# Masked products of two of each four heads kept in PSUM, and GpSimd's subtractions in 256-column pieces

**Profiler page.** How to read it: one execution, slowest core, us unless ns; L and a number is a source line. 1 busy time by engine, 2 the same in 40 slices (tenths; PEclk the granted TensorE clock), 3 DMA queues, 4 the chain that set the end, 5 groups by cost and what they waited for, 6 DMA issues and landing times.

```text
span 288.8 us, 4549 instructions; the slowest of 8 cores (283.2 to 288.8 us)
## 1 busy us (share of the span) xinstructions
PE 244.6 (85%) x1656; PEld 194.8 (67%) x1656; DVE 201.7 (70%) x401; ACT 159.3 (55%) x349; POOL 105.6 (37%) x98
## 2 busy tenths in 40 slices
PE   0477999568898879996689499989997999999996
PEld 0455987445566548893466366758886999879795
DVE  2998455999597915868996998825897567644232
ACT  2570761578778952542697659955561446462320
POOL 0384399950101082096703901190061404060000
PEclk9997989997999979899799999999997988999999
DMA  6984634325000024013130040004029363100002
GB/s 163 353 252 116 284 143 160 135 84 136 0 2 2 1 74 148 0 20 128 23 159 2 1 148 0 0 3 145 2 79 252 106 237 124 79 0 0 2 0 73
DMA packets 5205, 26.26 MB, mean 91 GB/s; under 512 B 704, under 2 KB 960, under 8 KB 2496
## 3 DMA queue, kind: packets, MB, share of 16 engines
q1 hardware_dynamic: 5184, 25.98, 27.6%
HBM read 25.46 MB, written 0.52 MB: 90 GB/s over the span
## 4 chain that ended last, share of the span: by engine, by line
PE 66%; DVE 19%; issue 8%; ACT 3%; DMA 2%; SPq 0%; DVEq 0%; ACTq 0%
PE ps L834 14%; PE ps L820 12%; PE ps L1000 7%; PE ps L1011 7%; PE ps L886 6%; PE ps L911 6%; DVE tile L628 4%; PE ps L875 4%; DVE tile L636 3%; DVE w L691 3%; PE ps L969 3%; DVE w L686 2%; PE ps L1051 2%; PE ps L1063 2%; DMA xh<-in_x 2%
## 5 line engine op out<-in xcount | busy, mean ns | idle before, releaser
L289 POOL TENSOR_TENSOR w<-staged,w 128x512 fp32r<-128x512 f32 x50 | 71.1, 1452 | 70.9 <-ACT w L391 60.8
L437 ACT ACTIVATE tile<-tile,least 128x512 f32<-128x512 f32 x64 | 46.1, 723 | 25.7 <-DVE least L636 25.7
L636 DVE CUSTOM_DVE_ANT_0 tile<-tile,away 128x512 f32<-128x512 f32 x64 | 52.0, 831 | 0.0
L628 DVE SCALAR_TENSOR_TENSOR tile<-ps,mask 128x512 f32<-128x512 f32 x64 | 42.4, 684 | 7.9 <-PE ps L875 7.9
L886 PE MATMUL ps<-ident,tile 128*128 128x128 f32 x256 | 38.8, 283 | 7.3 <-ACT pT L450 7.3
L450 ACT ACTIVATE pT<-ps 128x512 f32<-128x512 f32 x64 | 37.0, 594 | 11.1 <-PE ps L886 10.7
L886 PEld LDWEIGHTS ps<-ident,tile 128*128 128x128 f32 x256 | 29.3, 142 | 20.3 <-ACT tile L437 8.9
L820 PE MATMUL ps<-enc,w 128*128 128x512 f32 x96 | 31.2, 434 | 4.3 <-DVE keys L586 2.8
L391 ACT ACTIVATE w<-staged 128x512 fp32r<-128x512 f32 x52 | 28.3, 620 | 5.9 <-PE ps L834 3.2
L691 DVE TENSOR_TENSOR w<-staged,w 128x512 fp32r<-128x512 f32 x30 | 26.0, 912 | 4.0 <-ACT w L391 3.9
L1000 PEld LDWEIGHTS ps<-xT,w 128*128 128x128 f32 x192 | 25.8, 199 | 4.5 <-DVE hT L752 3.0
(11 more groups left out here) (84 smaller groups left out, 347.9 us busy)
## 6 DMA issues: line engine op xcount, KB each, us to landing
staged<-in_weights SPq DMA_DIRECT2D x20, 1024.0 KB, 5.5
staged<-in_enc SPq DMA_DIRECT2D x1, 1024.0 KB, 4.8
bias_out<-in_rows SPq DMA_DIRECT2D x3, 256.0 KB, 6.6
xr<-in_x SPq DMA_DIRECT2D x2, 256.0 KB, 4.1
xh<-in_x SPq DMA_DIRECT2D x2, 256.0 KB, 5.4
bias_v<-in_rows SPq DMA_DIRECT2D x2, 256.0 KB, 10.1
mask<-in_mask_self SPq DMA_DIRECT2D x1, 512.0 KB, 5.8
mask<-in_mask_cross SPq DMA_DIRECT2D x1, 512.0 KB, 3.1
```

What stands on the lines that cost most here:

```text
L289: pool.tensor_tensor(block_part(n, LO)[:, c], staged[:, n % STAGES, c], block_part(n, HI)[:, c].bitcast(F32), ALU.subtract).then_inc(w_lo[ ...
L437: act.activation(tile[:, u % TILES], tile[:, u % TILES], ACT.Exp, scale=-1.0, bias=least[:, u % TILES:u % TILES + 1], accum_out=rowsum[:, ...
L628: dve.scalar_tensor_tensor(tile[:, u % TILES], score_bank(u), -float(HD) ** -0.5, mask[:, t], ALU.mult, ALU.mult).then_inc(masked, 1)
L636: dve.tensor_tensor_reduce(out=tile[:, u % TILES], in0=tile[:, u % TILES], in1=away[:, t], scale=1.0, scalar=3.0e38, op0=ALU.add, op1=ALU.min,
```

**Starting point.**

| what | value |
|---|---|
| time before, median of 3 | 291.4 us (288.64 to 310.75) |
| the profiled execution's own time | 290.59 us |
| span of its slowest core | 288.8 us |
| TensorE matmul busy | 244.6 us (85%) |
| VectorE busy | 201.7 us (70%) |
| ScalarE busy | 159.3 us (55%) |
| GpSimd busy | 105.6 us (37%) |
| self-attention steps | about 46.6 to 105 us |
| cross-attention steps | about 131 to 192 us |
| mask multiply (L628), 64 of 128x512 | 42.4 us busy, mean 684 ns |
| add and minimum (L636), 64 of 128x512 | 52.0 us busy, mean 831 ns |
| GpSimd subtraction (L289), 50 of 128x512 | 71.1 us busy, mean 1452 ns |

**Reference program.**

```python
def attention(q, k, v, mask):
    scores = einsum('bhqd,bhkd->bhqk', q, k) / sqrt(HD)
    scores = scores * mask - 10000.0 * (1.0 - mask)
    return einsum('bhqk,bhkd->bhqd', softmax(scores), v)

def L0(x, enc):                     # x, enc: (4, 512, 512)
    q, k, v = split(layernorm(x) @ w_qkv + b_qkv)
    x = x + merge(attention(q, k, v, mask_self)) @ w_ao + b_ao
    q = layernorm(x) @ w_q + b_q
    k, v = split(enc @ w_kv + b_kv)
    x = x + merge(attention(q, k, v, mask_cross)) @ w_co + b_co
    return x + gelu(layernorm(x) @ w1 + b1) @ w2 + b2

def L1(x, enc):                     # one head of 512, no mask
    probs = softmax((x @ w_q.T) @ (enc @ w_k.T).T / sqrt(512))
    return x + alpha * (probs @ (enc @ w_v.T)) @ w_o.T
```

**Patch.** For heads 0 and 1 of each four, the mask multiply writes its product back into the scores' own PSUM bank, and the add-and-minimum reads it there and writes the SBUF tile. Heads 2 and 3 go through the SBUF tile as before. The wait for the tile to be free moves, for heads 0 and 1, from the multiply to the add. TensorE's next four scores also wait for the add of head 1. GpSimd's subtraction of a chunk of 512 columns becomes two of 256 columns, with one signal after the second.

```diff
--- before.py
+++ after.py
@@ -77,6 +77,7 @@
 TILES = 8
 P_HEADS = 6
 LAG = GH
+KEPT = 2
 
 
 INV_AT, SPREAD_AT, SCALE_AT, PV_AT, SCALE_TAKE_AT, CTX_AT, ROUND_AT, REST_AT = 2, 2, 3, 5, 3, 7, 7, 10
@@ -102,6 +103,7 @@
 ALIGN = 32
 REGION = 40 * 1024
 KEEP_UP = 6
+PIECE = H // 2
 TABLE_LOADS = 7
 
 
@@ -286,8 +288,12 @@
             def rest_of_block(n):
                 for c in range(C - VECTOR_CHUNKS.get(BLOCKS[n], 0)):
                     pool.wait_ge(w_hi[n], c + 1)
-                    pool.tensor_tensor(block_part(n, LO)[:, c], staged[:, n % STAGES, c],
-                                       block_part(n, HI)[:, c].bitcast(F32), ALU.subtract).then_inc(w_lo[n], 1)
+                    for first in range(0, H, PIECE):
+                        last = pool.tensor_tensor(block_part(n, LO)[:, c, first:first + PIECE],
+                                                  staged[:, n % STAGES, c, first:first + PIECE],
+                                                  block_part(n, HI)[:, c, first:first + PIECE].bitcast(F32),
+                                                  ALU.subtract)
+                    last.then_inc(w_lo[n], 1)
 
             def round_block(n):
 
@@ -621,20 +627,23 @@
             def apply_mask(which, i):
 
                 u, (g, t, j) = which * UNITS + i, unit(i)
-                if u >= TILES:
+                if j >= KEPT and u >= TILES:
 
                     dve.wait_ge(turned, u - TILES + 1)
                 dve.wait_ge(scores, u // GH + 1)
-                dve.scalar_tensor_tensor(tile[:, u % TILES], score_bank(u), -float(HD) ** -0.5, mask[:, t],
-                                         ALU.mult, ALU.mult).then_inc(masked, 1)
+                dve.scalar_tensor_tensor(score_bank(u) if j < KEPT else tile[:, u % TILES], score_bank(u),
+                                         -float(HD) ** -0.5, mask[:, t], ALU.mult, ALU.mult).then_inc(masked, 1)
 
             def add_away(which, i):
                 u, (g, t, j) = which * UNITS + i, unit(i)
                 dve.wait_ge(masked, u + 1)
                 if i < GROUP:
                     dve.wait_ge(away_done, QT * which + t + 1)
-                dve.tensor_tensor_reduce(out=tile[:, u % TILES], in0=tile[:, u % TILES], in1=away[:, t], scale=1.0,
-                                         scalar=3.0e38, op0=ALU.add, op1=ALU.min,
+                if j < KEPT and u >= TILES:
+
+                    dve.wait_ge(turned, u - TILES + 1)
+                dve.tensor_tensor_reduce(out=tile[:, u % TILES], in0=score_bank(u) if j < KEPT else tile[:, u % TILES],
+                                         in1=away[:, t], scale=1.0, scalar=3.0e38, op0=ALU.add, op1=ALU.min,
                                          accum_out=least[:, u % TILES:u % TILES + 1]).then_inc(added, 1)
 
             def attention(which):
@@ -869,6 +878,7 @@
                 if u:
 
                     pe.wait_ge(masked, u)
+                    pe.wait_ge(added, u - GH + KEPT)
                 for n, (q, k) in enumerate(PASSES):
                     for j in range(GH):
                         rows = slice(j * HD, (j + 1) * HD)
```

**Effect.** The edit saved 1.1% of the run time.

The changed kernel takes 286.6 us (median; 286.26 to 288.03) against 290.5 us of the kernel before on the same chip: ratio 0.989 (95% interval 0.984 to 0.994), faster by 1.1%.

The account below looks back on a forecast made before the run. VectorE was taken to set the pace where the change acts, held up by GpSimd. Savings of 2.1 + 1.3 + 2.25 + 1.5 + 2 + 1.3 = 10.4 us, counted as 8, took about 290 us to 282, range 278 to 288.

Parts of the forecast that it names:

- how a held operation is let in: VectorE operations with only SBUF operands wait until a GpSimd instruction ends; shorter ones shrink remaining holds, 1.5 us less.
- Heads 0 and 1 in PSUM: Their holds in attention go: 2.1 us in self-attention's first steps, 1.3 us at 134 to 143, 2.25 us at 160 to 165.
- The pieces elsewhere: Shorter GpSimd pieces save 2 us before 24 us, 1.3 us at 211.76 us, 1.5 us on remaining holds.
- The clock: In later steps a lower granted clock and nearly as loaded TensorE and ScalarE take some back: 8 counted of 10.4 us.
- TensorE's added wait: TensorE's wait for head 1's add costs nothing, since that add runs before head 3's multiply, waited for anyway.
- the way to a slower kernel that I feared most: PSUM-writing multiplies take 0.1 us or more longer, and GpSimd delivers low halves late to TensorE at the start: 294 us.
- my rivals: Outcomes beside the forecast gain: within 2%, chance 0.31; slower by over 2%, chance 0.05, with 294 us as the strongest way.

**Why the prediction was right in direction and its gain twice too large.**

I forecast 282 us (278 to 288) from about 290; the kernel takes 286.6 against 290.5. The time lies inside the range, but the gain is 3.9 us where I counted 8, and a gain over 2%, to which I gave 0.64, did not come. That the time fell inside the range is luck: a larger gain than I counted and a loss that I did not see nearly cancel.

**Main cause of the outcome.** The change gains some 15 us and loses 11 of them in a single instruction. The add-and-minimum of the third head, between SBUF operands, is held (it has started, and its work waits) for 11.65 us at the start of self-attention, on seven of eight cores of the profiled execution, until GpSimd's back-to-back instructions run out; before the change no add took over 1.82 us. With GpSimd made to pause once for VectorE's third add, and nothing else altered, the kernel took 275.3 us against 290.1 before (ratio 0.952, where the change as it is has 0.989). With that pause 2.5 us later the hold grew from 1.54 to 4.00 us and the time to 279.4 us.

**The step that failed** was how a held operation is let in. The prediction reads the trace as VectorE operations with only SBUF operands "being held up until a GpSimd instruction ends", and takes from it that shorter GpSimd instructions shorten every remaining hold by a third to a half. That was true in the profile of before, where each held add was served at the first or second end of a GpSimd instruction, and in the changed kernel's cross-attention (0.81 to 1.22 us per held add, where the longest before took 1.75 to 1.82). It was false where GpSimd ran 256-column pieces in a long stream: there the add was passed over for 15 further instructions. The pieces alone did it: with subtractions whole and the PSUM reads kept, no add exceeded 1.8 us, and the kernel took 282.5 us; with pieces and no PSUM reads, three of eight cores held their first add for 14.02 to 14.03 us, and the kernel took 288.8 us.

The Trainium skill ("SBUF — State Buffer", section "Who interferes with whom") says that a VectorE instruction with two SBUF inputs contends with a GpSimd instruction that reads SBUF, and one with at most one SBUF input, outside the two-port modes, does not. The traces agree: adds that read PSUM took 680 ns beside the same GpSimd work. The Trainium skill's summary on that page ("SBUF — State Buffer", section "Summary: rules for kernel authors") has the second to issue blocked "until the first finishes". The kernel before agrees (a hold of at most 1.2 us), but for 13 adds that started at most 0.05 us ahead of the end of a GpSimd instruction and waited for the next end. The changed kernel does not, with its 11.65 us, and the measurement decides.

**Heads 0 and 1 in PSUM: right in kind, the size not settled.** I took their holds out (2.1 us in self-attention, 1.3 + 2.25 us in cross-attention, 5.65 us in all). With that part alone the kernel took 282.5 us against 290.1. Not all of these 7.6 us are holds. From TensorE's first instruction to the first scores, where that part changes nothing, the cores took 33.6 to 33.9 us before (35.3 on the profiled one) and 32.3 to 32.4 us with it (33.9 on three): from 36.2 to 46.2 us the granted clock was 0.81 to 0.83 on every core before, and 1.00 on every core with it. From the first scores to the last add, self-attention took 52.3 to 52.4 us instead of 54.0 to 55.0, and cross-attention 51.2 to 52.7 instead of 55.1 to 58.0. Beside the pieces the PSUM reads are worth less, some 3 us. The five cores without a long hold that had pieces alone spanned 272.4 to 275.9 us; the eight that had both, and the pause, 269.9 to 273.4.

**The pieces elsewhere: right.** I counted 2 us before the first scores, 1.3 us at the MLP's start and 1.5 us for holds in attention. The stretch from the normalised rows to the first scores took 32.6 us with PSUM reads alone and 30.4 with pieces too: 2.2 us. At the MLP's start three subtractions took 3.44 us instead of 5.11, and the third hidden block began 1.2 us sooner. From the first scores to the last add, six of eight cores with whole subtractions and PSUM reads took 51.24 to 51.27 us in cross-attention, and all eight of the changed kernel 50.22 to 50.24: 1.0 us. In self-attention the core that escaped the long hold took 51.5 us, against 52.3 to 52.4: 0.8 us more. The three chain rows of the changed kernel at the MLP's start:

```profile
211.79 3.44 DVE w L700 x3
215.23 0.77 DVE hT L759
216.02 1.39 DVE hT L761
```

**The clock: a loss, but not where I put it.** I took 2.4 us off for a lower granted clock and busier engines. On the core profiled before, the granted clock was 0.77 and 0.81 in the two stretches from 24.0 to 31.4 and from 37.2 to 46.6 us, and 0.91 through the MLP. On the core profiled after, the same work ran at 1.00 (the last 36 matmuls before the first scores in 8.19 us, not 9.46; the MLP 2.6 us shorter). So part of what the stages gain is clock. Whether the change brings it is not settled: the mean clocks of the cores were 0.953 to 0.971 in the profiled execution before and 0.98 to 1.00 in all four executions with the pause, but single cores of other executions of the kernel before reached 0.988. The changed kernel loses clock in the hold. On its held core (start and end, length, TensorE busy, granted clock, DMA share, GB/s):

```profile
49.50:55.10 5.60, 2.00 (x20) 1.00 0.58 189
55.10:68.80 13.70, 5.46 (x26) 0.50 0.37 115
```

TensorE was busy for 2.00 of the first 5.60 us of the hold, and then for 13.7 us the clock was granted at the lower of its two levels (1.2 and 2.4 GHz). On the core without a hold it stayed at 1.00 from 42 to 95 us.

**No cost where none was expected.** TensorE's added wait showed no idle time of its own. Of the way to a slower kernel that I feared most, neither half came: a multiply that writes PSUM takes 7 ns more, not 100, and the first scores came earlier (at 41.4 to 44.9 us on the cores, not 44.5 to 47.1). None of my rivals named the long hold.

**What stays open** is what decides whether an add is let in. Its place within the GpSimd instruction is not enough: of the first adds with pieces and no PSUM reads, one that started 108 ns after a piece lost 0.5 us and one that started 117 ns after it lost 13.3 us. I saw no long hold with 512-column subtractions, on eight cores before and eight with PSUM reads alone, in one profiled execution each.

**What to carry to other kernels.**

Where VectorE works between SBUF operands beside GpSimd, cutting GpSimd's instructions shorter is no bound on the wait: look for the one instruction whose duration is many times its group's minimum, because it counts as busy and hides in a mean. Give VectorE one operand in PSUM where a bank is free until then, or put one semaphore wait into GpSimd's list where VectorE must get in; here 0.7 us of GpSimd's idle time bought 11 us. Compare the cores of one execution as well: the one that escaped the hold showed the price before any experiment.

**What the runs showed of the hardware that I had not expected.**

An add-and-minimum between SBUF operands waited through 16 to 19 GpSimd instructions that followed each other without a gap, subtractions, additions and rounding copies alike (11.65 us with 15 started after it, 14.02 us with 18), and ended about 0.55 us after GpSimd's last one. Whether this happens differs between cores that run the same program in the same execution (three of eight, seven of eight), and it appeared only with 256-column pieces. On the profiled core the granted clock of TensorE was 0.50 for 13.7 us, from within the hold on. GpSimd's own times tell whether VectorE is let in: before the change its 512-column subtractions took 1.72 to 1.73 us where an add had just been let in ahead of them and 1.27 us where none had; through the long hold every 256-column one took 0.72 to 0.74 us, so none shows that it gave way.
